# The value projection with tokens on partitions, and the fused weight of the prologue in two column blocks

### Which function is being tuned?

```python
h = einsum('bct,bcd->bdt', x, weights[condition])        # b: 64, c and d: 32, t: 512
q, k, v = h @ Wq.T, h @ Wk.T, h @ Wv.T                    # 512, 128 and 128 columns
attn = softmax(rope(q) @ rope(k).T / sqrt(16) + causal)   # per head
x = x + (attn @ v) @ Wo.T
y = x @ W.T + 2 * einsum(einsum(x, A), gates(x @ Wr.T), B)    # 8 experts of rank 16
x = x + y @ Wf.T + bias + sum_e coeffs[e] * scales[e] * (y @ Af[e].T) @ Bf[e].T
```

### Which lines change?

- v is projected with the mixed tokens stationary and the 128 columns of the weight moving: per tile 12 products of 128 columns, 24 a pair, in place of 12 products of 256 columns a pair. The result has tokens on partitions, so the two transposes and the first copy are gone.
- The weight that the fused block reads (`w2b2`) is loaded, rounded and subtracted as two blocks of columns (256 early, 384 later) and no longer as rows; ScalarE's, VectorE's and GpSimd's prologue orders are changed with it.
- The scales come in the load of the update's factors and no longer in a load of their own. The loads on SyncE no longer wait for the k and v weights. Three blank products are added ahead of the first real one, and the first mixing product moves behind two update products.
- In the last body the transposed gates and the experts' products come later in TensorE's order.

The diff, cut to its core:

```diff
-BLANK_PRODUCTS = 7
+EARLY = 2 * P
+BLANK_PRODUCTS = 10
...
+        def w2b2_part(early, half):
+            return slice(2 * half, 2 * half + 2), slice(0, EARLY) if early else slice(EARLY, D + E2 * R2)
...
-            sp.dma_start(cw[:, 0:2, :], cs).then_inc(sm["cw_in"], 16)
...
-            sp.wait_ge(wkv_in, 16)
+            first_condition(sp, SEQ_PER_TILE - 1)
+            sp.dma_start(const[:, :], consts).then_inc(sm["const_in"], 16)
             sp.dma_start(wfull[:, :, :], wf).then_inc(sm["wf_in"], 16)
-            sp.dma_start(const[:, :], consts).then_inc(sm["const_in"], 16)
-            sp.dma_start(w2b2_raw[:, 0:2, :], w2b2[:, 0:2, :]).then_inc(sm["w2_in"], 16)
-            sp.dma_start(w2b2_raw[:, 2:4, :], w2b2[:, 2:4, :]).then_inc(sm["w2_rest"], 16)
...
+            sp.dma_start(w2b2_raw[:, :, 0:EARLY], w2b2[:, :, 0:EARLY]).then_inc(sm["w2_in"], 16)
+            sp.dma_start(w2b2_raw[:, :, EARLY:], w2b2[:, :, EARLY:]).then_inc(sm["w2_rest"], 16)
...
-            w2b2_low(0)
-            w2b2_low(1)
+            w2b2_low(True)
             rope_sum(0, 0)
             k_low(0)
+            rope_sum(0, 1)
             k_blocks_low(0, 0, 0)
-            rope_sum(0, 1)
-            k_blocks_low(0, 0, 1)
             q_low(0, 1)
             rope_sum(0, 2)
+            k_blocks_low(0, 0, 1)
             q_low(0, 2)
+            w2b2_low(False)
+            shift(0, 0)
             k_blocks_low(0, 1, 0)
-            shift(0, 0)
-            k_blocks_low(0, 1, 1)
             shift(0, 1)
             normalise(0, 0)
             normalise(0, 1)
+            k_blocks_low(0, 1, 1)
+            rope_sum(1, 0)
+            k_low(1)
             wo_low(0)
-            rope_sum(1, 0)
             wo_low(1)
...
-            def value_high(n):
+            def value_copy(n):
                 act.wait_ge(sm["kv_done"], n + 1)
-                nc.scalar.copy(vT[:, :], b_q[0][:, 2 * P:4 * P]).then_inc(sm["v_copied"], 1)
-
-            def value_copy(n):
-                act.wait_ge(sm["vT"], n + 1)
                 if n > 0:
                     act.wait_ge(v_scr[0], 16 * n)
                     act.wait_ge(v_scr[1], 16 * n)
-                nc.scalar.copy(vst[:, :, :].rearrange("p t n -> p (t n)"), b_o[:, 0:2 * P]).then_inc(sm["v_out"], 1)
+                nc.scalar.copy(vst[:, :, :].rearrange("p t n -> p (t n)"), b_q[0][:, 2 * P:4 * P]).then_inc(sm["v_out"], 1)
...
+            mix_high(0, 1)
             wq_high(1)
             wq_high(2)
-            mix_high(0, 1)
             wq_high(3)
             load_rest()
             full_high(0)
             full_high(1)
-            w2b2_high(0)
+            value_copy(0)
+            w2b2_high(True, 0)
             full_high(2)
-            w2b2_high(1)
-            value_high(0)
-            w2b2_high(2)
-            w2b2_high(3)
+            w2b2_high(True, 1)
+            k_high(0)
             full_high(3)
-            k_high(0)
             k_blocks_high(0, 0)
+            q_high(0, 1)
             k_blocks_high(0, 1)
-            q_high(0, 1)
-            value_copy(0)
             mix_high(1, 0)
-            load_wo()
+            w2b2_high(False, 0)
             q_high(0, 2)
+            w2b2_high(False, 1)
             fused_high(0)
             fused_high(1)
             mix_high(1, 1)
-            wo_high()
             exps(0, 0)
             exps(0, 1)
+            router_high()
             fused_high(2)
-            router_high()
-            value_high(1)
+            value_copy(1)
+            wo_high()
...
-                    dve.wait_ge(sm["v_copied"], n + 1)
+                    dve.wait_ge(sm["v_out"], n + 1)
...
-            mix_low(0, 1)
             full_weight(0)
             full_weight(1)
             full_low(0)
             full_weight(2)
+            rope(0, 0)
             full_low(1)
             full_weight(3)
-            rope(0, 0)
+            rope(0, 1)
             full_low(2)
             full_low(3)
-            rope(0, 1)
-            w2b2_low(2)
-            w2b2_low(3)
+            w2b2_low(True)
             rope(0, 2)
             mix_low(1, 0)
             add_identity(0)
+            w2b2_low(False)
+            fused_low(0)
             language_biases()
-            fused_low(0)
             add_identity(1)
...
-                project(n, b_q[0][:, 2 * P:4 * P], D + P).then_inc(sm["kv_done"], 1)
+                for t in range(2):
+                    last = split_product(b_q[0][:, 2 * P + P * t:3 * P + P * t],
+                                         [(hT_hi[:, c, t], hT_lo[:, c, t], wqkv_hi[:, c, D + P:QKV],
+                                           wqkv_lo[:, c, D + P:QKV]) for c in range(C)])
+                last.then_inc(sm["kv_done"], 1)
...
-            def transpose_v(n):
-                pe.wait_ge(sm["v_copied"], n + 1)
-                if n == 0:
-                    pe.wait_ge(sm["const_in"], 16)
-                else:
-                    pe.wait_ge(sm["oT_l"], 2 * (n - 1) + 1)
-                for t in range(2):
-                    last = nc.tensor.transpose(b_o[:, P * t:P * t + P], vT[:, P * t:P * t + P], ident)
-                last.then_inc(sm["vT"], 1)
...
-                        if c < 2:
-                            pe.wait_ge(sm["w2b2_l"], c + 1)
-                        else:
-                            pe.wait_ge(sm["w2b2_l_dve"], c - 1)
+                    if m in (0, 2) and c in (0, 2):
+                        pe.wait_ge(sm["w2b2_l" if c == 0 else "w2b2_l_dve"], m // 2 + 1)
...
-                transpose_v(n)
...
-                if pair(p):
+                if pair(p) and k < PAIRS - 2:
                     transpose_gated(p, 0)
                 values(k, 2)
                 values(k, 3)
-
-                if pair(p):
+                if k == PAIRS - 2:
+                    transpose_gated(p, 0)
...
-            mix(0, 0)
             update_product(0, 1)
             update_product(1, 1)
+            mix(0, 0)
             mix(0, 1)
             update_product(2, 1)
             update_product(3, 1)
             project_kv(0)
             project_q(0, 1)
             project_q(0, 2)
-            transpose_v(0)
```

More of the change, by code:

```diff
@@ L21 @@
 NUMBERS = HALF + P
+SCALES = 4
+HALF_UPDATE = 2 * D + SCALES
 LANG_BIAS = 5.0
@@ L40, with program @@
 UNITS = 4
-BLANK_PRODUCTS = 7
+EARLY = 2 * P
+BLANK_PRODUCTS = 10
 UNIT = 2 * HKV * S
-def program(nc, x, xT, cond, lang, wcond, wqkv, wo, w2b2, a2r, wf, afbf, cs, bias, consts, out):
+def program(nc, x, xT, cond, lang, wcond, wqkv, wo, w2b2, a2r, wf, afbf, bias, consts, out):
     x_t = x.rearrange("(n b) c f -> n (b c) f", b=SEQ_PER_TILE)
@@ L79, in program @@
         a2r_sb = sb("a2r_sb", [P, C, ROUT])
[L80 to L83, removed]
+        afbf_sb = sb("afbf_sb", [P, 2 * HALF_UPDATE - SCALES])
+        af_sb = [afbf_sb[:, HALF_UPDATE * e:HALF_UPDATE * e + D] for e in range(2)]
+        bf_sb = [afbf_sb[:, HALF_UPDATE * e + D:HALF_UPDATE * e + 2 * D] for e in range(2)]
+        scales = afbf_sb[:, 2 * D:HALF_UPDATE].rearrange("p (w e) -> p w e", w=2)
+        weight = sb("weight", [P, 2])
         bias_sb = sb("bias_sb", [P, D])
@@ L96, in program @@
         k_sum = sb("k_sum", [P, 2 * P])
-        vT = sb("vT", [P, 2 * P])
         vst = sb("vst", [P, 2, P])
@@ L113, in program @@
         xres = wfull[:, 0:2, :].rearrange("p a (b n) -> p (a b) n", b=2)
-        y = afbf_sb[:, 0:2, :]
-        x1 = afbf_sb[:, 2:4, :].rearrange("p a (b n) -> p (a b) n", b=2)
+        y = afbf_sb[:, 0:2 * D].rearrange("p (t n) -> p t n", t=2)
+        x1 = afbf_sb[:, HALF_UPDATE:HALF_UPDATE + 2 * D].rearrange("p (c n) -> p c n", c=C)
         x1_even = [wfull_hi[:, 2 * a:2 * a + 2, :].rearrange("p a (b n) -> p (a b) n", b=2) for a in range(2)]
@@ L176, in gated_columns @@
             return output_banks(p, t)[0][:, HALF:HALF + P]
-        names = """const_in cond_in cw_in wf_in w2_in wo_in a2r_in bias_in zeroed wkv_h wkv_l wq_h wq_l wq_l_pool wo_h wo_l
+        names = """const_in cond_in wf_in w2_in wo_in a2r_in bias_in zeroed wkv_h wkv_l wq_h wq_l wq_l_pool wo_h wo_l
             scaled wprod wfull_sum wfull_h wfull_l w2b2_h w2b2_l w2b2_l_dve fused_sum fused_h fused_l a2r_h a2r_l
-            mixed hT_h hT_l q_done kv_done rope_terms roped v_copied vT v_out qT_h qT_l kT_h kT_l kbd_h kbd_l
+            mixed hT_h hT_l q_done kv_done rope_terms roped v_out qT_h qT_l kT_h kT_l kbd_h kbd_l
             scored masked maxed shifted expd summed inverted normed pT pT_sb pv oT_h oT_l
             wo_done x1_sum x1_h x1_l fin gate_steps gate_exp gated ghT ghT_h ghT_l fin2 y_sb
-            xres_in ids_in w_first biased x1_l_last w2_rest wo_l_dve"""
+            xres_in ids_in biased x1_l_last w2_rest wo_l_dve"""
         sm = {n: sem(n) for n in names.split()}
         wkv_in = sem("wkv_in")
+        w_first = [sem("w_first_pool"), sem("w_first_sync")]
         wq_in = [sem(f"wq_in{half}") for half in range(2)]
@@ L198, in unit, with first_condition @@
             return UNITS * k + u
```

(75 more changed lines are left out.)

### What did one profiled run look like?

How to read it: one execution, slowest core, us unless ns; L and a number is a source line. 1 busy time by engine, 2 the same in 40 slices (tenths; PEclk the granted TensorE clock), 3 DMA queues, 4 the chain that set the end, 5 groups by cost and what they waited for, 6 DMA issues and landing times.

```text
span 297.5 us, 6358 instructions
## 1 busy us (share of the span) xinstructions
PE 286.7 (96%) x2266; PEld 270.8 (91%) x2266; DVE 204.7 (69%) x489; ACT 131.7 (44%) x289; POOL 185.1 (62%) x176
## 2 busy tenths in 40 slices
PE   5999799999999999999999999999999998999995
PEld 4589699798989999999999999999999998998994
DVE  1389787665867588676878587757867586748554
ACT  1487362835462426434652446243643464234221
POOL 4078689767794758574875479375857488475010
PEclk9999999999999999999999999999999999999999
DMA  7980541023102240113202320215011200203011
GB/s 218 369 325 1 163 121 44 1 35 112 39 3 32 64 156 5 26 46 115 70 18 55 107 76 2 36 45 172 4 28 44 91 18 19 55 0 108 35 37 71
DMA packets 34433, 22.06 MB, mean 74 GB/s; under 512 B 21602, under 2 KB 28386, under 8 KB 34274
## 3 DMA queue, kind: packets, MB, share of 16 engines
q1 hardware_dynamic: 32002, 17.42, 20.1%
q10 hardware_dynamic: 2272, 4.22, 4.4%
q0 software_dynamic: 128, 0.02, 0.0%
HBM read 16.40 MB, written 5.24 MB: 73 GB/s over the span
## 4 chain that ended last, share of the span: by engine, by line
PE 77%; DVE 9%; POOL 7%; ACT 3%; issue 2%; DMA 2%; DVEq 0%; SPq 0%; POOLq 0%
PE b_qkv L1046 29%; PE b_out L1046 17%; PE b_s L1046 9%; PE b_po L1156 5%; PE b_mix L1059 4%; DVE rope_sin L725 2%; PE b_out L1222 2%; PE b_s L1141 2%; PE b_po L1141 2%; POOL q_sum L328 2%; PE b_out L1230 2%; POOL wqkv_raw L313 2%; DMA cw<-cs_dram 2%; PE b_out L1220 2%; POOL QT_lo L308 1%
## 5 line engine op out<-in xcount | busy, mean ns | idle before, releaser
L313 POOL TENSOR_TENSOR wqkv_raw<-wqkv_raw,rowmax 128x512 f32<-128x512 f32 x32 | 33.6, 1051 | 61.9 <-DVE rowmax L737 61.8
L1046 PE MATMUL b_qkv<-hT_hi,wqkv_hi 128*128 128x256 f32 x192 | 54.2, 282 | 0.0
L1046 PE MATMUL b_qkv<-hT_hi,wqkv_lo 128*128 128x256 f32 x192 | 54.0, 281 | 0.0
L1046 PE MATMUL b_qkv<-hT_lo,wqkv_hi 128*128 128x256 f32 x192 | 54.0, 281 | 0.0
L532 ACT ACTIVATE wqkv_raw<-wqkv_raw 128x512 f32<-128x512 f32 x32 | 20.1, 630 | 57.6 <-POOL wqkv_raw L313 57.6
L318 POOL TENSOR_TENSOR wqkv_raw<-wqkv_raw,rowinv 128x512 f32<-128x512 f32 x32 | 34.1, 1068 | 5.3 <-DVE rowinv L745 5.2
L1046 PEld LDWEIGHTS b_qkv<-hT_hi,wqkv_hi 128*128 128x128 f32 x192 | 36.3, 189 | 0.6 <-DVE hT_lo L699 0.5
L1046 PEld LDWEIGHTS b_qkv<-hT_lo,wqkv_hi 128*128 128x128 f32 x192 | 36.3, 189 | 0.0
L1046 PEld LDWEIGHTS b_qkv<-hT_hi,wqkv_lo 128*128 128x128 f32 x192 | 36.3, 189 | 0.0
L347 POOL TENSOR_TENSOR Kbd_lo<-kT_lo,const 128x512 fp32r<-128x512 f32 x32 | 33.6, 1058 | 0.6
L731 DVE TENSOR_TENSOR wqkv_raw<-b_s,const 128x512 f32<-128x512 f32 x32 | 22.1, 691 | 14.0 <-PE b_s L1046 13.5
(11 more groups left out here) (192 smaller groups left out, 768.9 us busy)
## 6 DMA issues: line engine op xcount, KB each, us to landing
xt<-x_dram SPq DMA_DIRECT2D x16, 256.0 KB, 3.6
wfull<-xT_dram SPq DMA_DIRECT2D x8, 512.0 KB, 3.4
out_dram<-afbf_sb SPq DMA_DIRECT2D x16, 256.0 KB, 2.1
wqkv_raw<-wqkv_dram ACTq DMA_DIRECT2D x3, 512.0 KB, 6.2
w2b_raw<-w2b_dram SPq DMA_DIRECT2D x2, 640.0 KB, 8.2
afbf_sb<-afbf_dram ACTq DMA_DIRECT2D x2, 512.0 KB, 5.2
wfull<-wf_dram SPq DMA_DIRECT2D x1, 1024.0 KB, 6.4
w2b_raw<-wo_dram ACTq DMA_DIRECT2D x1, 1024.0 KB, 5.7
```

The lines of the kernel that those rows point to most:

```text
L313: nc.gpsimd.tensor_tensor(att[:, u % 2], att[:, u % 2], m, ALU.subtract).then_inc(sm["shifted"], 1)
L1046: last = nc.tensor.matmul(dst, a, b, start=(first and c == 0 and n == 0), stop=(final and c == len(chunks) - 1 and n == 2))
```

### How long did it take before?

| | before |
|---|---|
| time, median of 3 | 299.38 us (299.36 to 299.5) |
| profiled execution: time, span | 299.54 us, 297.5 us |
| TensorE matmul busy | 286.7 us (96%), 2266 products |
| TensorE weight load busy | 270.8 us (91%) |
| VectorE busy | 204.7 us (69%) |
| GpSimd busy | 185.1 us (62%) |
| ScalarE busy | 131.7 us (44%) |
| chain that ended last | PE 77%, DVE 9%, POOL 7%, ACT 3%, issue 2%, DMA 2% |

### What was predicted before the run?

The prediction took TensorE to bound the kernel from the second body on; 299.4 + 8 (v projection) - 3.4 (prologue and last body) = 304.0 us, forecast as 303.0 since part of the early loss hides in waits, range 296.5 to 306.0.

### What happened to the run time?

New time over old: 1.0356, so slower.

The changed kernel takes 310.5 us (median of 4, 308.91 to 310.92) against 299.44 us before (median of 4, 299.36 to 299.66): slower, ratio 1.0356 with a 95% interval of 1.0311 to 1.0401. The profiled execution took 310.92 us, its span 308.9 us.

What follows compares the result with a forecast made beforehand.

Steps and rivals of the forecast that it cites:

- the gain of 3.4 us: Prologue and last body: 1.9 us from faster first update products plus 1.5 us for column blocks and the reordered last body.
- The price of the new v projection: TensorE, v projection: 24 products at 0.11 us, 2.64 us against 1.65; loses 6 us over six pairs, up to 2 over two.
- Hidden part of the early loss: First two projected pairs: part of their loss of up to 2 us hides in waits, lowering 304.0 to 303.0 us.
- The earlier start: Prologue, first two update products: with more blank products ahead they may run at the later pace, 1.9 us less.
- The column blocks: Prologue: they take work from GpSimd ahead of q's low parts, releasing first scores; 1.5 us gained, reordered last body included.
- The new last body: Last body, reordered: a gain, given within the 1.5 us shared with the column blocks.
- Loads that crowd the projection's weights: Prologue: loads that no longer wait may crowd the k and v weights, but those have slack; no size given.

### Why was the prediction wrong?

Forecast were 303.0 us with a range of 296.5 to 306.0. The direction held; the time, 310.5 us, lies 4.5 us above the range. The main cause of the slowdown, three quarters of it, is the new v projection: with it alone the kernel took 307.9 us, 8.3 us more than the kernel before it. The step of the prediction that failed is another one, the gain of 3.4 us that it took off for the prologue and the last body: with the old v projection put back, they cost 4.2 us.

- **The price of the new v projection: right.** The prediction took 0.11 us as the pace of weight loads and priced the narrow products by it, 8 us in all at most. The changed kernel's products of 128 columns start 0.111 us apart, 2.67 us for 24, where the old 12 with their transposes took 1.65 us. That it is the load and not the width was shown with products of 64 columns, which kept the same 0.11 us, and by products in the kernel before whose weight has 64 columns, which take 0.064 us with 128 moving. The prediction said that no row has the pace of a product of 128 columns; the row of the two transposes, 0.22 us, had it, 0.11 us each. The Trainium skill, "TensorE: Matmul & The Clock Gate", section "LDWEIGHTS (loading the stationary operand)", puts a load at its columns / 1.2 in ns, which gives an estimate of 107 ns for 128; the trace agrees, with loads 111 ns apart. The same page's section "Back-to-back issue gap" has about 81 ns for a stream of loads and products of 128 columns; by the measurement it is 111 ns here.
- **Hidden part of the early loss: nearly none.** The forecast let 1 of the 8 us vanish in waits of the prologue. Measured were 8.3 us for v alone.
- **The earlier start: right in direction, with a smaller size.** For faster update products, the first products of the kernel, 1.9 us were given. The first two took 1.98 us and not 3.59, 1.6 us less, and the first k products started 1.2 us earlier. The added blank products are not shown to be the cause: the kernel with v in 64 columns, which has only the old seven, had its first two at 1.96 us, and one with all ten took 2.48 us for them. The start moves by itself, from 14.9 to 16.2 us among four kernels with the same orders up to there.
- **The column blocks: the step that failed.** The prediction gave 1.5 us for less work on GpSimd ahead of the first scores and for the new last body. It asked of the prologue only what would come earlier, and put at nothing what the new orders set ahead of the first scores' mask. The time from the first k products to the first scores did shrink by 1.1 us with the old v projection. But on VectorE the second block's low part now stands ahead of the mask and waits 1.9 us for ScalarE, and the language biases (1.7 us, 34.22 to 35.92) follow it, while finished scores wait from 34 us on. The kernel before had the biases in that place at no cost, since VectorE there waited 1.2 us for the scores. The second scores came 0.9 us later than before, after a wait of 1.86 us on TensorE, and behind that gap the granted clock fell to 0.50, so that the third fused block (12 products of the fused weight) took 1.6 us longer. With the language biases alone moved behind the third fused weight's low part, the kernel took 307.5 us, 3.0 us less. So the term of -3.4 us for prologue and last body together was +2.8 us by the difference of 11.1 and 8.3, and +4.2 us as measured with the old v projection.
- **What is left of the prologue: open.** From the second pair's k products to its scores the changed kernel takes 24.1 us against 22.0 before; 1.0 of that is v, and with the old v projection 1.2 us were lost there as well. In that stretch ScalarE rounds the output weight ahead of the first probabilities, and GpSimd makes its low parts ahead of the second pair's key blocks. That this is the cause is not shown: with the biases late and this rounding moved ahead of the second pair's v as well, the kernel took 308.2 us, but GpSimd's work now held up VectorE instead.
- **The new last body: no gain.** From the last mixing product to the end it is 65.1 us before and 66.0 us with the new orders and the old v projection, in one profile each.
- **Loads that crowd the projection's weights:** the forecast saw slack. It was there in the changed kernel. In the profile with the old v projection put back, a half of q's weight landed at 16.30 us and the first k products started at 18.32 us, so the slack is thin. Up to 1.5 of the 4.2 us may be this.

### What carries over to other kernels?

Price a change of a product's shape by its loads as well as by its columns: swapping the sides so that 24 products of 128 columns stand where 12 of 256 stood doubles the loads, and loads of 128 columns followed each other hardly faster (0.111 us) than products of 256 moving columns (0.119 us). Rows with narrow products in them, here the transposes and one of 188 columns, showed that pace before the change was made. And where an engine's orders are written by hand, look at what stands ahead of each result that another engine waits for. The language biases, of no importance to anything near, cost nothing ahead of the mask as long as VectorE was early there; once a column block that waits for ScalarE stood ahead of them, moving them away gave 3 us, about half of it by the clock that had fallen in the gap.

### What did the runs show of the hardware?

- Idle time of TensorE can be paid twice: 32 to 38 us of the changed kernel's span were about half idle, and the granted clock was then 0.50 to 0.68 between 38 and 42 us, with 1.6 us more for one block of 12 products. It isn't always: with the old v projection put back, a wait of 1.84 us before the second scores was followed by a clock of 1.00.
- Small operations of VectorE between SBUF and SBUF were held up beside GpSimd's large ones: 1.32 and 1.20 us in place of 0.29 and 0.23, for 128 columns. The cast of the language biases took 0.17 us in the kernel with the first mask moved ahead of the column block, where GpSimd stood still just then. In the changed kernel it took 1.19 us and ended at 35.41 us, GpSimd's part of the second column block at 35.38; with the biases moved back it took 0.70 us and ended at 42.04 us, GpSimd's key blocks at 42.02; in the kernel before 0.74 us, 31.96 and 31.93 us. So the cast itself is short, and its length is what was left of GpSimd's operation.
- A full stream isn't enough to keep the clock either. With 48 products of 64 columns in a row, TensorE was recorded as busy throughout, and the granted clock still fell to 0.50 for about 10 us (one execution). The stream of 24 products of 128 columns (2.7 us long) had no such fall from 95 us to 227 us, where the granted clock reads 1.00.
- With 128 columns moving, the records of plain float32 products in the kernel before followed each other after 0.111 us where each loads 128 columns of weight and after 0.064 us where each loads 64.
